# Sixteen row gathers of a recommendation tower moved from the first pass of layer 1 into the small picks

## The chip, the cores and the metric

One core of a Trainium2 chip runs the whole program. The metric is the device time of one launch in microseconds, the median of several runs. The engines are named as in the profile: PE (TensorE), DVE (VectorE), ACT (ScalarE), POOL (GpSimd), SP (SyncE); each has its own instruction queue, and they wait for each other through semaphores.

## The reference

For 2048 samples, 32 embedding tables (64 columns each; 1000, 1250, 12500 or 125000 rows) are looked up, each row is summed over its 64 columns, and the 496 products of two different sums go with 16 dense features into a three-layer perceptron:

```python
    def _L0_rec_ref(x):
        s = jnp.sum(x, axis=-1)
        return s[:, ROW] * s[:, COL]
    e = jnp.stack([tbl_0[ids[:, 0]], ..., tbl_31[ids[:, 31]]], axis=1)
    z = _L0_rec_ref(e)
    h = jnp.concatenate([z.reshape(z.shape[0], -1), dense_ctx], axis=1)
    h = jnp.maximum(h @ W_top1 + b_top1, 0.0)      # 512 -> 512
    h = jnp.maximum(h @ W_top2 + b_top2, 0.0)      # 512 -> 256
    y = h @ W_top3                                 # 256 -> 1
```

## The kernel before, in words

The batch is 16 tiles of 128 samples, in four groups (g = 0 to 3) of four tiles. Only sums of rows are needed, so most tables are never gathered: DVE sums every row of a table, and PE picks the right sum of each sample with a one-hot matrix product. There are three kinds of tables:

- 21 small tables (1000 or 1250 rows). PE makes distances between ids and row numbers (L780, L784, signal `dist_done`), ACT turns them into 0/1 indicators (L426, signal `hot_done`), and PE multiplies them with the row sums: one "small pick" (`small_pick`, L803) of 33 products for each of the 16 tiles. Each pick raises the semaphore `picked` by one. DVE takes each pick out of PSUM (`small_take`, L558, signal `taken`); PSUM holds two picks at a time.
- 5 middle tables (12500 rows). SP streams them into five slots, DVE sums them (`mid_sum`, L572 and L575), and after the first pass PE picks (`mid_pick`, L817) and DVE takes (`mid_take`, L591) the sums, five for a group. Of the first two tables, the second half of the columns is added to the first half in SBUF by an accumulating DMA, issued by POOL (`add_half_rows`, L367).
- 6 tables whose rows are gathered by POOL, one indirect DMA for each table f and tile, 128 rows of 256 bytes each. `four(f, g)` (L370) issues the four of a group. Tables f = 0 and 1 (`NFIRST` = 2) are needed in the first pass, and land in `rows`; tables f = 2 to 5 are needed in the second pass, and land in `rows_last`: group 0 in `feat_rows`, group 1 in `prods` (free when the early products of the small tables are done, `zE_ready` 2), groups 2 and 3 in the slots (free when the middle tables are summed).

The 512 inputs of layer 1 are split. The early half needs small tables and f = 0, 1 alone. In the **first pass**, for each group, PE transposes the early half (L831), ACT copies it (L453), and PE runs four blocks m of layer 1 (L854); each block raises `h_done` by one, 16 in all, and ACT keeps it (L460). Then come the five middle picks of group 0, and the **second pass**: per group the late half of layer 1, and layer 2 (L867), with the picks of the next group between.

The order on each engine is written out by hand; only semaphores hold one engine against another. POOL's order in front of the second pass is: gathers of f = 0, 1 for g = 0, 1; the two accumulating DMAs; gathers of f = 0, 1 for g = 2, 3; gathers of f = 2 to 5 for g = 0, then g = 1, then g = 2 and 3. DVE's `early_group(2)` and `early_group(3)` read the rows of f = 0, 1 of their group (L601); `late_z(g)` reads those of f = 2 to 5.

Of the kernel before, what the change touches and what calls it, by code (L numbers as in the profile page):

```python
# [19 lines left out]
GROUPS = 4  # L20
GT = TILES // GROUPS
# [9 lines left out]
NFIRST = 2  # L31
# [100 lines left out]
def pieces(k):  # L132

    return sum(len(SLOTS_OF[i]) for i in range(k))
# [28 lines left out]
def l1_done(u):  # L163

    return MT1 * (u + 1) if u < GROUPS else MT1 * GROUPS + (MT1 + MT2) * (u - GROUPS) + MT1


def dlrm_tower(nc, dense, ids, qconst, hotc, maskc, small, mids, big, w1, b1, w2, b2, w3, out):
    ctx = ExitStack()
    with ctx:  # L170
# [6 lines left out]
        def sem(name):  # L177
            return ctx.enter_context(nc.semaphore(name))
# [117 lines left out]
        picked = sem("picked")  # L296
# [6 lines left out]
        h_done = sem("h_done")  # L303
# [9 lines left out]
        @block.sync  # L313
        def _(sp):
            sp.dma_start(ids_sb[:, :, :], ids).then_inc(d_ids, 16)
            sp.dma_start(q_sb[:, :], qconst).then_inc(d_q, 16)
            for c in range(CHUNKS):
                sp.dma_start(lot[:, c * SLOT:(c + 1) * SLOT],
                             small[:, c * SLOT:(c + 1) * SLOT]).then_inc(d_small[c], 16)
            for k in ADDED:  # L320
                sp.dma_start(slots[:, SLOTS_OF[k][0], :], mids[k][:, 0, :]).then_inc(d_mid[k][0], 16)
            sp.dma_start(dense_sb[:, :, :], dense).then_inc(d_dense, 16)
            sp.dma_start(b1_sb[:, :], b1).then_inc(d_vec, 16)
            sp.dma_start(w1_sb[:, :, :], w1).then_inc(d_w1, 16)
            sp.dma_start(w2_sb[:, :, :], w2).then_inc(d_w2, 16)

            def mid_half(k, i):
                sp.dma_start(slots[:, SLOTS_OF[k][i], :], mids[k][:, i, :]).then_inc(d_mid[k][i], 16)


            places = [(k, i) for k in range(NMID) for i in range(len(SLOTS_OF[k]))]
            for n, (k, i) in enumerate(places):
                if n == NSLOT - 1:
                    sp.wait_ge(featT_done, len(FEAT_BANKS))
                if n >= NSLOT:
                    sp.wait_ge(mid_summed, n - NSLOT + 1)
                if k not in ADDED:
                    mid_half(k, i)
            sp.wait_ge(mid_summed, pieces(NMID))
            sp.dma_start(b2_sb, b2).then_inc(d_last, 16)  # L340
            sp.dma_start(w3_sb, w3).then_inc(d_last, 16)
            sp.wait_ge(y_made, TILES)
            sp.dma_start(out, y_sb[:, :]).then_inc(d_out, 16)
            sp.wait_ge(d_out, 16)

        @block.gpsimd
        def _(pool):
            pool.memset(ident[:, :], 0.0).then_inc(ident_zero, 1)
            pool.memset(identb[:, :], 0.0).then_inc(ident_zero, 1)
            pool.wait_ge(ident_zero, 2)  # L350
            for m in (identb, ident):
                pool.affine_select(out=m[:, :], in_=m[:, :], compare_op=ALU.not_equal, fill=1.0, base=0,
                                   pattern=[[-1, P]], channel_multiplier=1).then_inc(ident_ready, 1)
            pool.wait_ge(d_ids, 16)

            def gather(f, t):

                pool.indirect_dma_start(  # L358
                    out=rows[:, f, t, :] if f < NFIRST else rows_last[t // GT][:, f - NFIRST, t % GT, :], out_offset=None, in_=big[f],
                    in_offset=bass.IndirectOffsetOnAxis(  # L360
                        ap=ids_sb[:, t, NSTREAM + f:NSTREAM + f + 1].bitcast(U32), axis=0),
                ).then_inc(d_big[f][t // GT], 16)

            def add_half_rows(k):

                pool.wait_ge(d_mid[k][0], 16)
                pool.dma_start(slots[:, SLOTS_OF[k][0], :], mids[k][:, 1, :], accum_op=ALU.add,  # L367
                               max_dma_last_dim=2 * SLOT).then_inc(d_added[k], 16)

            def four(f, g):  # L370
                for t in range(g * GT, (g + 1) * GT):
                    gather(f, t)


            four(0, 0)
            pool.wait_ge(featT_done, len(FEAT_BANKS))
            four(1, 0)
            pool.wait_ge(dist_done, 24)
            four(0, 1)
            pool.wait_ge(dist_done, 33)  # L380
            four(1, 1)
            for k in ADDED:
                add_half_rows(k)

            pool.wait_ge(picked, SMALL_PICKS)
            step = 0
            for g in (2, 3):
                for f in range(NFIRST):
                    if step:
                        pool.wait_ge(h_done, step)  # L390
                    four(f, g)
                    step += 2
            for g in range(GROUPS):
                if g == 1:

                    pool.wait_ge(zE_ready, 2)
                if g == 2:

                    pool.wait_ge(mid_summed, pieces(NMID))
                    step = l1_done(GROUPS - 1) + 1  # L400
                for f in range(NFIRST, NBIG):
                    pool.wait_ge(h_done, step if g >= 2 else min(step, l1_done(GROUPS - 1)))
                    four(f, g)
                    step += 1 + (f - NFIRST) % 2
        @block.scalar
        def _(act):
            n = 0
# [609 lines left out]
```

## Time and profile before

| | us |
|---|---|
| median of 3 runs | 225.39 (224.86 to 225.43) |
| the profiled execution, whole | 227.09 |
| its span, first to last instruction | 225.3 |
| PE busy | 162.3 (72%) |
| DVE busy | 132.4 (59%) |
| POOL busy | 96.3 (43%) |
| ACT busy | 75.4 (33%) |

The whole execution is 1.8 us longer than its span. The stages, by the span's clock: distances up to about 31 us, small picks to 61.5, first pass to 112, middle picks of group 0 to 134, second pass to the end. "remote", "issue" and "another core or an unknown queue" are the profile's words for a wait whose end it can't put down to an instruction that finished just then.

### The profile page before, as it was taken

How to read it: one execution, taken by the hardware profiler on the slowest of the kernel's cores; microseconds unless marked ns; L12 is line 12 of the kernel's file. 1: busy time of each engine (PE TensorE's matmuls, PEld its weight loads, DVE VectorE, ACT ScalarE, POOL GpSimd, SP SyncE). 2: the span in 40 equal slices, each digit the busy share in tenths (PEclk: the TensorE clock that was granted, in tenths of full speed). 3: DMA queues.
4: the chain of work that ended last, by engine and by line, in shares of the span. 5: the costliest groups of instructions: out<-in, count | busy, mean ns of one | idle time of the engine just before them, and what ended most of it. 6: DMA issues, size and time to landing. Idle time of an engine off the chain costs nothing.

```text
span 225.3 us, 3228 instructions
## 1 busy us (share of the span) xinstructions
PE 162.3 (72%) x1200; PEld 98.4 (44%) x1200; DVE 132.4 (59%) x373; ACT 75.4 (33%) x139; POOL 96.3 (43%) x106
## 2 busy tenths in 40 slices
PE   0297985974889778547920217978959699999993
PEld 0144244853745233113520113636726386578482
DVE  1799932687799998960030162518534392986533
ACT  2299953681147434323300002314113142222220
POOL 1704676000077757656577600575717576000000
PEclk9999557697999999965995555896979979999998
DMA  7999999999815992121111100010101111000000
GB/s 178 427 412 425 393 386 414 318 309 243 183 22 153 384 357 60 23 70 17 22 26 27 25 4 0 19 26 17 23 12 26 23 24 23 1 3 0 0 0 1
DMA packets 6878, 28.60 MB, mean 127 GB/s; under 512 B 2192, under 2 KB 2800, under 8 KB 5200
## 3 DMA queue, kind: packets, MB, share of 16 engines
q1 hardware_dynamic: 3024, 21.58, 24.7%
q0 software_dynamic: 3616, 6.36, 13.8%
q10 hardware_dynamic: 224, 0.47, 0.7%
q8 instruction: 9, 0.15, 0.2%
q14 instruction: 5, 0.04, 0.1%
HBM read 28.40 MB, written 0.01 MB: 126 GB/s over the span
## 4 chain that ended last, share of the span: by engine, by line
PE 50%; another core or an unknown queue 18%; DVE 12%; issue 10%; ACT 9%; DVEq 0%; ACTq 0%
PE psH L854 22%; PE psH L867 8%; PE psL L803 5%; PE psD L780 5%; PE psL L817 4%; DVE unread L591 4%; ACT area L426 3%; PE psZ L831 2%; ACT mask_z L453 2%; PE psD L784 2%; ACT hotm L426 1%; DVE prods L558 1%; PE psD L790 1%; ACT feat_rows L416 1%
## 5 line engine op out<-in xcount | busy, mean ns | idle before, releaser
L854 PE MATMUL psH<-mask_z,w_sb 128*128 128x512 f32 x128 | 66.6, 650 | 8.4 <-ACT mask_z L453 6.0
L358 POOL DMA_INDIRECT rows<-in_big,ids_sb x32 | 31.6, 986 | 46.3 <-PE psL L803 23.8
L358 POOL DMA_INDIRECT slots<-in_big,ids_sb x32 | 30.8, 962 | 31.0 <-PE psH L854 18.0
L591 DVE SCALAR_TENSOR_TENSOR unread<-q_sb,lom,psL 128x98 bf16<-128x98 f32 x80 | 20.2, 314 | 37.4 <-remote 21.4
L854 PEld LDWEIGHTS psH<-mask_z,w_sb 128*128 128x128 f32 x128 | 25.1, 206 | 34.4 <-issue 22.2
L867 PE MATMUL psH<-w_sb,lot 128*128 128x256 f32 x128 | 32.6, 410 | 2.6 <-DVE lot L686 2.6
L867 PEld LDWEIGHTS psH<-w_sb,lot 128*128 128x128 f32 x128 | 25.6, 208 | 7.5 <-DVE lot L686 3.2
L453 ACT ACTIVATE mask_z<-psZ 128x512 f32<-128x512 f32 x16 | 9.5, 594 | 47.6 <-PE psZ L831 30.7
L817 PE MATMUL psL<-msums,hotm 128*128 128x98 bf16 x80 | 13.4, 220 | 14.3 <-issue 12.3
L780 PE MATMUL psD<-featAT,hotc_sb 96*128 96x512 bf16 x44 | 19.5, 534 | 2.1 <-ACT mask_z L426 1.1
L831 PE MATMUL psZ<-ident,area 128*128 128x128 f32 x64 | 10.9, 298 | 14.0 <-issue 7.6
L485 ACT ACTIVATE lot<-lot 128x512 f32<-128x512 f32 (+1 forms) x20 | 10.5, 544 | 29.8 <-DVE lot L686 28.1
L686 DVE TENSOR_TENSOR lot<-psH,lot 128x512 f32<-128x512 f32 (+1 forms) x20 | 11.3, 582 | 15.6 <-PE psH L854 10.0
L575 DVE TENSOR_REDUCE msums<-slots 128x49 f32<-128x3136 f32 x6 | 20.4, 3411 | 0.0
L460 ACT ACTIVATE lot<-psH,b_sb 128x512 f32<-128x512 f32 x16 | 11.0, 687 | 25.3 <-PE psH L854 14.6
L358 POOL DMA_INDIRECT feat_rows<-in_big,ids_sb x16 | 15.1, 946 | 9.2 <-remote 5.2
L358 POOL DMA_INDIRECT prods<-in_big,ids_sb x16 | 15.1, 943 | 7.0 <-issue 4.6
L817 PEld LDWEIGHTS psL<-msums,hotm 128*128 128x128 bf16 x80 | 8.4, 105 | 19.5 <-issue 17.1
L426 ACT ACTIVATE hotm<-psD 128x512 bf16<-128x512 f32 x20 | 11.8, 592 | 14.4 <-PE psD L790 6.7
L831 PEld LDWEIGHTS psZ<-ident,area 128*128 128x128 f32 x64 | 8.1, 150 | 19.4 <-issue 10.7
L558 DVE TENSOR_TENSOR prods<-psL,mask_z 128x376 f32<-128x376 f32 x16 | 8.5, 548 | 13.7 <-PE psL L803 6.8
L700 DVE TENSOR_TENSOR slots<-psH,slots 128x512 f32<-128x512 f32 x8 | 5.5, 690 | 15.8 <-remote 9.1
(66 smaller groups left out, 255.2 us busy)
## 6 DMA issues: line engine op xcount, KB each, us to landing
slots<-in_mid SPq DMA_DIRECT2D x8, 1568.0 KB, 35.5
lot<-in_small SPq DMA_DIRECT2D x4, 1568.0 KB, 13.8
slots<-in_mid POOLq DMA_DIRECT2D x2, 1568.0 KB, 23.5
w_sb<-in_w SPq DMA_DIRECT2D x1, 1024.0 KB
rows<-in_big,ids_sb POOLq DMA_INDIRECT x32, 6.3
w_sb<-in_w SPq DMA_DIRECT2D x1, 512.0 KB
slots<-in_big,ids_sb POOLq DMA_INDIRECT x32
hotc_sb<-in_hotc ACTq DMA_DIRECT2D x1, 384.0 KB
```

The source lines that it names most:

```text
L358: pool.indirect_dma_start(out=rows[:, f, t, :] if f < NFIRST else rows_last[t // GT][:, f - NFIRST, t % GT, :], out_offset=None, in_=big[f ...
L426: act.activation(dst, src, ACT.Relu, bias=1.0, scale=-1.0).then_inc(hot_done, 1)
L453: act.activation(zT[:, u % 2, c, :], psZ[:, 0, :], ACT.Copy).then_inc(zT_copied, 1)
L575: v.reduce_sum(msums[:, k, i * QM // 2:(i + 1) * QM // 2], r.rearrange("p (r d) -> p r d", d=D), axis=AX.X).then_inc(mid_summed, 1)
L591: last = v.scalar_tensor_tensor(out=unread[:, n % 2, t, :], in0=iota, scalar=lom[:, tile, k:k + 1], in1=psL[:, n % 2, t * QM:(t + 1) * QM] ...
L686: v.tensor_tensor(h1T[:, g % 2, m, b], psH[:, n % 2, b], h1part[:, g, m, b], ALU.add).then_inc(h1_added, 1)
L780: t_.matmul(o, hotc_sb[:, i * P:(i + 1) * P], featAT[:, g * GB:(g + 1) * GB], start=True, stop=True).then_inc(dist_done, 1)
L803: last = t_.matmul(psL[:, n % 2, c0:c1], hots[g][:, k, t * P:(t + 1) * P], parts[i][:, c0:c1], start=(i == 0), stop=(i == 2))
L817: last = t_.matmul(psL[:, n % 2, t * QM:(t + 1) * QM], hotm[:, j % HOT_RING, t * P:(t + 1) * P], mparts[k][i], start=(i == 0), stop=(i == 2))
L831: last = t_.transpose(psZ[:, 0, t * P:(t + 1) * P], z[:, t, c * P:(c + 1) * P], ident[:, :])
L854: last = t_.matmul(psH[:, n % 2, :], w1_sb[:, k0 + c, m * P:(m + 1) * P], zT[:, u % 2, c, :], start=(c == 0), stop=(c == KE - 1))
L867: last = t_.matmul(psH[:, n % 2, t * H2:(t + 1) * H2], h1T[:, g % 2, c, b:b + P], w2_sb[:, c, :], start=(c == 0), stop=(c == MT1 - 1))
```

## The change

The four fours of f = 0, 1 for g = 2, 3 no longer wait for all 16 small picks, and then for 2, 4 and 6 blocks of the first pass. They wait for 3, 7, 11 and 15 small picks. The fours of f = 2 to 5 of group 0 now wait for 16 picks and then for 2, 4 and 6 blocks (before: 8, 9, 11 and 12); those of group 1 wait for 8, 9, 11 and 12 blocks (before: 14, 15, 16 and 16). Groups 2 and 3 keep their waits. No instruction is added or removed beside waits.

```diff
             for k in ADDED:
                 add_half_rows(k)
 
+            for n, (g, f) in enumerate(((2, 0), (2, 1), (3, 0), (3, 1))):
+                pool.wait_ge(picked, 3 + GT * n)
+                four(f, g)
             pool.wait_ge(picked, SMALL_PICKS)
             step = 0
-            for g in (2, 3):
-                for f in range(NFIRST):
-                    if step:
-                        pool.wait_ge(h_done, step)
-                    four(f, g)
-                    step += 2
             for g in range(GROUPS):
                 if g == 1:
                     pool.wait_ge(zE_ready, 2)
                 if g == 2:
                     pool.wait_ge(mid_summed, pieces(NMID))
                     step = l1_done(GROUPS - 1) + 1
                 for f in range(NFIRST, NBIG):
-                    pool.wait_ge(h_done, step if g >= 2 else min(step, l1_done(GROUPS - 1)))
+                    if step:
+                        pool.wait_ge(h_done, step if g >= 2 else min(step, l1_done(GROUPS - 1)))
                     four(f, g)
-                    step += 1 + (f - NFIRST) % 2
+                    step += 2 if g == 0 else 1 + (f - NFIRST) % 2
```

On POOL, behind the two accumulating DMAs (L367), stand the fours of f = 0, 1 into `rows` for groups 2 and 3, and the first four into `feat_rows` (f = 2, group 0). Before:

```order
20 L367 DMA slots<-in_mid 128x2x1568 [waits d_mid1_0]
21 L358 DMA rows<-in_big,ids_sb 128x64 [waits picked]
22 L358 DMA rows<-in_big,ids_sb 128x64 x3
23 L358 DMA rows<-in_big,ids_sb 128x64 [waits h_done]
24 L358 DMA rows<-in_big,ids_sb 128x64 x3
25 L358 DMA rows<-in_big,ids_sb 128x64 [waits h_done]
26 L358 DMA rows<-in_big,ids_sb 128x64 x3
27 L358 DMA rows<-in_big,ids_sb 128x64 [waits h_done]
28 L358 DMA rows<-in_big,ids_sb 128x64 x3
29 L358 DMA feat_rows<-in_big,ids_sb 128x64 [waits h_done]
```

In the changed kernel, the same place on POOL:

```order
20 L367 DMA slots<-in_mid 128x2x1568 [waits d_mid1_0]
21 L358 DMA rows<-in_big,ids_sb 128x64 [waits picked]
22 L358 DMA rows<-in_big,ids_sb 128x64 x3
23 L358 DMA rows<-in_big,ids_sb 128x64 [waits picked]
24 L358 DMA rows<-in_big,ids_sb 128x64 x3
25 L358 DMA rows<-in_big,ids_sb 128x64 [waits picked]
26 L358 DMA rows<-in_big,ids_sb 128x64 x3
27 L358 DMA rows<-in_big,ids_sb 128x64 [waits picked]
28 L358 DMA rows<-in_big,ids_sb 128x64 x3
29 L358 DMA feat_rows<-in_big,ids_sb 128x64 [waits picked]
```

The instructions and their order are the same; what moved is the semaphore that lets each four go. Everything behind them on POOL moves up with them.

## Rows read from the trace of the kernel before

**Rows 1.** The page: engines' busy time; the span in 40 slices.
```profile
PE 162.3 (72%) x1200; PEld 98.4 (44%) x1200; DVE 132.4 (59%) x373; ACT 75.4 (33%) x139; POOL 96.3 (43%) x106
...
PEclk9999557697999999965995555896979979999998
DMA  7999999999815992121111100010101111000000
```

**Rows 2.** The page: the chain that ended last, shares by engine.
```profile
PE 50%; another core or an unknown queue 18%; DVE 12%; issue 10%; ACT 9%; DVEq 0%; ACTq 0%
```

**Rows 3.** Stages: length; busy (xcount) of PE, PEld, DVE, ACT, POOL; clock, DMA share, GB/s.
```profile
36.50:61.50 25.00, 19.55 (x498) 15.70 (x498) 17.54 (x35) 12.06 (x24) 1.43 (x2) 0.80 1.02 286
61.50:77.50 16.00, 15.17 (x49) 7.09 (x47) 15.79 (x19) 8.72 (x15) 12.21 (x12) 1.00 0.49 165
77.50:103.00 25.50, 14.38 (x45) 6.47 (x44) 20.53 (x20) 9.06 (x15) 16.08 (x17) 0.90 0.41 134
...
112.00:134.00 22.00, 3.31 (x54) 2.73 (x51) 5.41 (x42) 0.44 (x1) 12.75 (x14) 0.64 0.12 22
134.00:142.00 8.00, 6.24 (x23) 3.57 (x24) 3.34 (x11) 1.19 (x2) 0.00 (x0) 0.50 0.00 0
...
191.00:225.00 34.00, 30.87 (x162) 21.03 (x162) 20.54 (x86) 6.47 (x12) 0.00 (x0) 0.99 0.01 2
```

**Rows 4.** The chain, 112 to 134 us: start, length, what.
```profile
113.32 2.74 another core or an unknown queue
...
117.12 8.82 another core or an unknown queue
...
127.01 4.63 another core or an unknown queue
...
131.91 1.76 DVE unread L591 x15
```

**Rows 5.** Timeline (start, length, instruction, [idle before]): third middle pick, third take.
```profile
113.96 0.20 PE L817 MATMUL psL<-mlast,hotm 128*128 128x98 bf16 x1
...
125.97 0.32 DVE L591 SCALAR_TENSOR_TENSOR unread<-q_sb,lom,psL 128x98 bf16<-128x98 f32 x1 [8.85 <-remote]
```

**Rows 6.** Timeline of ACT at the start of the small picks.
```profile
36.81 2.06 ACT L426 ACTIVATE lot<-psD 128x512 bf16<-128x512 f32 x4 [5.43 <-remote]
```

**Rows 7.** Gathers (L358) alone, 19 to 36.5 us: length, POOL busy, clock, DMA, GB/s.
```profile
19.00:36.50 17.50, 11.61 (x12) 0.70 1.01 403
```

**Rows 8.** Timeline of POOL: first or last DMA of a run of them.
```profile
35.30 2.62 POOL L367 DMA_DIRECT2D slots<-in_mid  x2
61.74 1.07 POOL L358 DMA_INDIRECT rows<-in_big,ids_sb  x1 [23.82 <-PE psL L803]
...
81.35 0.94 POOL L358 DMA_INDIRECT rows<-in_big,ids_sb  x1 [0.30 <-issue]
84.08 0.94 POOL L358 DMA_INDIRECT feat_rows<-in_big,ids_sb  x1 [1.79 <-remote]
...
109.06 0.94 POOL L358 DMA_INDIRECT prods<-in_big,ids_sb  x1 [2.47 <-PE psH L854]
...
127.78 0.94 POOL L358 DMA_INDIRECT prods<-in_big,ids_sb  x1 [0.30 <-issue]
```

**Rows 9.** Timeline of DVE: takes of the small picks 3, 7, 11 and 15.
```profile
39.08 0.55 DVE L558 TENSOR_TENSOR prods<-psL,mask_z 128x376 f32<-128x376 f32 x1 [1.22 <-PE psL L803]
...
45.28 0.55 DVE L558 TENSOR_TENSOR prods<-psL,mask_z 128x376 f32<-128x376 f32 x1 [0.71 <-PE psL L803]
...
55.03 0.55 DVE L558 TENSOR_TENSOR prods<-psL,mask_z 128x376 f32<-128x376 f32 x1 [0.79 <-PE psL L803]
...
60.67 0.55 DVE L558 TENSOR_TENSOR prods<-psL,mask_z 128x376 f32<-128x376 f32 x1 [0.62 <-PE psL L803]
```

**Rows 10.** Timeline of DVE: first middle sum; gathered rows of group 3.
```profile
66.36 3.41 DVE L572 TENSOR_REDUCE msums<-slots 128x98 f32<-128x3136 f32 x1
...
87.30 0.42 DVE L601 TENSOR_REDUCE s<-rows 128x4 f32<-128x256 f32 x1 [0.94 <-issue]
```

## The prediction

> **What bounds the kernel now.** I read the page first, then the chain of waits, then the stages, and last the timelines around the gathers. PE is the busiest engine, at 72% [rows 1], and the chain that ended last is half PE; but 18% of it is time that the profile gives to "another core or an unknown queue", and 10% more to "issue" [rows 2]. With one core running there is no other core. 18% of 225.3 us is about 40 us in which the chain stands still, and the question is where these lie.
>
> The stages tell. From 191 us on, with no gather on POOL, PE is busy 30.87 of 34 us. From 112 to 134, with POOL gathering, PE is busy 3.31 of 22 us, DVE 5.41, ACT 0.44: nobody works, and the DMA engines are 12% used [rows 3]. This stretch holds the five middle picks of group 0, a ping-pong between PE and DVE, and the chain through it has three standstills, 2.74, 8.82 and 4.63 us, 16.2 in all [rows 4]. The shape of one: PE's third pick started its last product at 113.96, and nothing of PE's stood before it, but DVE, which waits for that pick alone, took it at 125.97, after 8.85 us of "remote" idleness [rows 5]. So what is late is the signal from PE to the others, not the work. The last two takes, which found their picks ready, took 2.0 us: 1.76 in the chain's last piece, and 0.24 for the first instruction, which is not in it [rows 4].
>
> Where does this happen? POOL gathers without a pause from 109.06 to 127.78 (sixteen, into `prods`) [rows 8], and the standstills lie from 113.3 to 131.6. The same kind of idleness is in front of ACT at the start of the small picks, 5.43 us up to 36.81, just as POOL ends a run of gathers and issues the two accumulating DMAs at 35.30 [rows 6, 8]. From 77.5 to 103 PE is busy 14.38 of 25.5 us with 17 gathers on POOL. From 36.5 to 61.5, where POOL issues nothing beside the rest of the accumulating DMAs, PE is busy 19.55 of 25 us while it alternates with DVE [rows 3]. The one stretch that speaks against the pattern is 61.5 to 77.5: twelve gathers, and PE busy 15.17 of 16 us. So my reading is: signals of PE can come late while gathers are issued, not always, and where PE and DVE hand each product to and fro, each late one is paid in full. What the mechanism is, the trace doesn't tell.
>
> **The change part by part.**
>
> *When each four goes.* Picks 3, 7, 11 and 15 are taken at 39.08, 45.28, 55.03 and 60.67 [rows 9]. A gather follows the last after 0.94 + 0.30 us [rows 8], so a four is 5.0 us. POOL is free of the accumulating DMAs at 35.30 + 2.62 = 37.9 and then waits. The fours of f = 0, 1 run at about 39 to 44, 45 to 50, 55 to 60 and 61 to 66. Group 0's sixteen follow at 66 to 86 (before 84 to 107) and, their blocks being done by then or nearly, group 1's at 86 to 107 (before 109 to 129). The last gather ahead of the second pass thus ends near 107 where it ended at 128.7, and in front of the middle picks, not in them.
>
> *Middle picks (gain).* Without gathers beside them, the five takes follow each other at the rate of the last two, 1.0 us each, which with a short hand-over for each pick I put at 5.7 us. Now the first take ends at 113.32 and the last at 131.91 + 1.76 = 133.7 [rows 4], so the five last 21.4 us. The difference is -15.7 us. If they kept every standstill (because gathers aren't what makes signals late), the gain is 0; those are the bounds.
>
> *Clock behind them (gain).* After the idle stretch, 134 to 142 ran at a granted clock of 0.50, the lower level of 1.2 GHz, and PE was busy 6.24 us there [rows 3]. PE would come out of a stretch with less idleness. At the upper level half of that would be saved, 3.1 us; at worst nothing. I take -1, since five picks still alternate with takes.
>
> *First pass (loss).* Between 77.5 and 107 there were 20 gathers, and now there are 23, since POOL's own waits (1.79 and 2.47 us were such) [rows 8] mostly go. PE's idle time from 77.5 to 103 is 11.1 us beside 17 gathers [rows 3], 0.65 us each, so three more are 2 us; the bounds are 0, as from 61.5 to 77.5, and 3.5, at the rate of the middle picks below. I take +2.
>
> *Small picks (loss).* This is the term that the trace does not show: gathers beside small picks. Each of the 16 picks is handed to DVE and back, as the middle picks are. The low bound is the stretch from 61.5 to 77.5: twelve gathers, no standstill, 0. The high bound is the stretch of the middle picks: 16.2 us of standstill for its 14 gathers [rows 3, 4], 1.16 us each, so 18.5. The nearest in time, tables and destination are the 12 of f = 0, 1 from 19 to 36.5 and the 12 from 61.5 to 77.5, with one standstill of 5.43 us among them [rows 3, 6, 7]: 0.23 us for a gather, 3.6 us for sixteen. Because hand-overs are dense here, I take +4.
>
> *Transfers.* The gathers now share the DMA engines with the streams of the middle tables: the share from 36.5 to 61.5 is 1.02, at 286 GB/s [rows 3]. Sixteen gathers bring 16 x 128 x 256 B = 0.52 MB, 1.8 us at that rate. What is late then is the first middle sum; DVE starts it at 66.36 without any idle time [rows 10], and the DMA engines are all but idle from 62 to 67 (slice 11 is a 1) [rows 1], so some 4 us cover it: cost 0. If that cover were gone, it would be 1.8 us on DVE, whose first-pass sums end by 99, well ahead of 112. The Trainium skill ("DMA: Bandwidth & Descriptors", "Issuing engines are not separate DMA queues") says that DMAs of all issuers run on the same 16 engines and interleave, which speaks against putting gathers here. By that rule alone the change would cost at most those 1.8 us and gain nothing; the standstills, which lie where the DMA share is 0.12, aren't explained by it.
>
> *What waits for the gathers.* DVE reads rows of group 3 at 87.30 after 0.94 us of waiting [rows 10]; that wait goes. PE isn't waiting for it, so I count 0. The added waits on `picked` hold only gathers behind them; the first reader of those is DVE after 77 us.
>
> *Sum.* -15.7 - 1 + 2 + 4 = -10.7 us. The profiled execution's span of 225.3 becomes 214.6, its whole 227.1 becomes 216.4; the median of the runs was 1.7 us under the profiled execution, so I forecast **215 us**.
>
> **The rivals.** Differences under 0.3% (0.7 us) can't be told from no change here.
>
> 1. *The forecast*, 212 to 219: chance 0.45.
> 2. *Gain in full*: small picks pay nothing (as the twelve from 61.5 on), and the first pass stays as it was: -15.7 - 1 = -16.7, so 209; 207 with the whole 3.1 us of the clock, 211 with +2 in the first pass. For it: one standstill beside 24 early gathers. Against: POOL's run without a pause from 55 to 107. Chance 0.15.
> 3. *The standstills move along*: small picks pay 9 to 15 us for what the middle picks save. -16.7 + 2 + 12 = -2.7 in its middle: 220 to 226. For it: the idleness up to 36.81 lay right beside picks. Chance 0.17, of which 0.05 is within the 0.3%.
> 4. *It doesn't do what it seems to*: signals are late in the middle picks whatever POOL does; only waits of POOL change. 225, chance 0.08, of which 0.05 within.
> 5. *Slower*: each four beside the small picks holds up a pick by more than what a gather cost beside the middle picks. It decides from (16.7 - 2) / 16 = 0.92 us a gather; at the high bound it is -16.7 + 18.5 + 2 to 3.5 = +4 to +5, so 229 to 231, and from 226 with less. Chance 0.15; with what of cases 3 and 4 falls above, 0.20.
>
> **The numbers.** Time 215. The range is 207 to 229: all of cases 1 to 4 and the lower part of 5; about 0.1 is left out above and little below. The likeliest case's own range is 212 to 219. Faster: 0.45 + 0.15 + 0.10 = 0.70. Same: 0.10. Slower: 0.20.
>
> **What the profile of the changed kernel would show.** Right: no gather between 107 us (or the end of the first pass) and the first block of the second; the takes of group 0's middle picks about 1.1 us apart, with no "remote" idleness; the share of the unknown queue in the chain down from 18% to about 12%. The small-pick stage, 36.5 to 61.5 before, no more than 4 us longer. Wrong: "remote" idleness in front of takes (L558) or indicators (L426) inside the small picks, adding up to over 10 us; a first pass that ends 5 us or more later than 112 by the span's clock; or standstills in the middle picks with POOL idle, which would end my reading of the cause.

## The result and the profile after

| | before | changed |
|---|---|---|
| median of the runs timed together, us | 225.12 (223.36 to 227.41, 10 runs) | 220.96 (218.09 to 223.13, 10 runs) |
| profiled execution, whole / span, us | 227.09 / 225.3 | 218.78 / 217.0 |

The ratio is 0.978, with an interval of 0.9733 to 0.9827: the kernel is faster by 1.7 to 2.7%, and whether by more than 2% isn't settled. I had forecast 215 us. The profiled execution of before lies 2.0 us above its median, that of the changed kernel 2.2 us below, so the traces differ by 8.3 us and the medians by 4.2. What follows about stages is an account of the 8.3; each kernel was traced once.

The page of the changed kernel, busy time, slices and shares of the chain, as in [rows 1, 2] (the lines of the changed kernel are 1 lower than before's: L557 is the take L558, L802 the pick L803):

```profile
PE 165.0 (76%) x1200; PEld 98.7 (45%) x1200; DVE 131.9 (61%) x373; ACT 75.6 (35%) x139; POOL 96.2 (44%) x106
...
PEclk9999555858555999889979985999999679999999
...
PE 44%; another core or an unknown queue 20%; DVE 17%; ACT 11%; issue 5%; DMA 2%; SPq 0%; DVEq 0%; ACTq 0%
```

The work is the same; the profile still gives a fifth of the chain to the unknown queue. To see where, I cut both traces at the same events: first and last take of the small picks, first and last take of the middle picks of group 0. Columns: stretch, length, busy time (xcount) of PE, PEld, DVE, ACT, POOL; granted clock, DMA share, GB/s. Before:

```profile
36.50:62.00 25.50, 20.00 (x500) 15.91 (x499) 18.04 (x35) 12.06 (x24) 1.68 (x3) 0.80 1.00 281
62.00:112.30 50.30, 38.40 (x119) 17.62 (x120) 35.84 (x39) 20.39 (x34) 33.49 (x35) 0.90 0.38 124
112.30:133.60 21.30, 3.01 (x47) 2.43 (x44) 5.03 (x40) 0.14 (x1) 12.45 (x14) 0.64 0.12 22
133.60:225.30 91.70, 78.72 (x414) 52.73 (x414) 49.52 (x226) 20.74 (x38) 30.78 (x32) 0.89 0.07 12
```

Changed:

```profile
36.50:71.40 34.90, 24.94 (x500) 17.95 (x497) 18.08 (x35) 12.08 (x24) 14.56 (x16) 0.61 0.78 218
71.40:122.20 50.80, 38.07 (x118) 17.29 (x119) 35.86 (x37) 20.44 (x34) 32.67 (x34) 0.93 0.38 123
122.20:127.10 4.90, 2.63 (x49) 2.12 (x45) 4.85 (x40) 0.20 (x1) 0.00 (x0) 1.00 0.00 0
127.10:217.00 89.90, 76.46 (x414) 51.26 (x414) 49.39 (x226) 20.72 (x38) 30.76 (x32) 0.92 0.07 13
```

The middle picks fell from 21.3 to 4.9 us, with no gather beside them. The small picks (from the first take, at 36.8 before and 36.5 now, to the last) rose from 25.2 to 34.9 us. Fifteen of the sixteen moved gathers start beside them (38.97 to 71.24), the last at 72.49. The first pass (+0.5) and all behind the middle picks (-1.8) hardly moved. Sum: -0.3 + 9.7 + 0.5 - 16.4 - 1.8 = -8.3.

The chain of the changed kernel, pieces of the small picks (start, length, what), which answers to [rows 4]:

```profile
39.27 3.21 another core or an unknown queue
...
48.18 3.16 another core or an unknown queue
...
60.40 3.90 another core or an unknown queue
...
70.40 1.89 issue
```

The same on DVE's timeline (start, length, engine, line, operation; in brackets the idle time before it and its releaser): an undisturbed take, and three others. Behind it POOL's timeline beside the first two, and the last product of the pick that DVE takes at 42.50:

```profile
38.72 0.55 DVE L557 TENSOR_TENSOR prods<-psL,mask_z 128x376 f32<-128x376 f32 x1 [1.22 <-PE psL L802]
42.50 0.55 DVE L557 TENSOR_TENSOR prods<-psL,mask_z 128x376 f32<-128x376 f32 x1 [3.23 <-remote]
...
51.36 0.55 DVE L557 TENSOR_TENSOR prods<-psL,mask_z 128x376 f32<-128x376 f32 x1 [3.19 <-remote]
...
64.32 0.55 DVE L557 TENSOR_TENSOR prods<-psL,mask_z 128x376 f32<-128x376 f32 x1 [3.92 <-remote]
```

```profile
38.97 1.07 POOL L358 DMA_INDIRECT rows<-in_big,ids_sb  x1 [1.46 <-PE psL L802]
40.35 1.00 POOL L358 DMA_INDIRECT rows<-in_big,ids_sb  x1 [0.31 <-issue]
41.66 0.95 POOL L358 DMA_INDIRECT rows<-in_big,ids_sb  x1 [0.30 <-issue]
42.91 0.94 POOL L358 DMA_INDIRECT rows<-in_big,ids_sb  x1 [0.30 <-issue]
47.86 0.94 POOL L358 DMA_INDIRECT rows<-in_big,ids_sb  x1 [4.01 <-PE psL L802]
```

```profile
40.19 0.17 PE L802 MATMUL psL<-wlast,area 128*128 128x16 bf16 x1
```

One standstill for each four: three begin 0.3 us behind the first gather of their four, the last (which the profile calls "issue", and which lies mostly behind the last take, 70.84 to 71.39) 1.7 us behind, and all end while their four is being issued. The pick was done by 40.4 and was taken at 42.50. An undisturbed take waits 1.2 us too, while PE makes the pick; what is late is the 2 us above that.

So the length of a standstill in the chain isn't the loss: PE may be at work in a part of it. A better measure is the time from the end of a pick's last product to its take, where DVE has nothing else to do. It is 0.04 us for an undisturbed take. In the changed kernel four of the sixteen takes are late by that measure, by 2.14, 1.94, 2.90 and 1.38 us (picks done at 40.36, 49.42, 61.42 and 69.46, taken at 42.50, 51.36, 64.32 and 70.84): 8.4 of the 9.7 us. PE's granted clock was lower as well (0.61 in this stage against 0.80), and the same products took 24.9 us of busy time instead of 20.0; the late takes leave about 1.3 us for that and all else.

### The profile page after: what moved, and what is told of

It reads as the page before. It is cut to its first block, busy times and chain, and to the rows that moved or that the text cites. A ratio compares the mean times of both kernels' runs of the same rounds, so it can differ in the third digit from the quotient of the medians.

```text
span 217.0 us, 3228 instructions
## 1 busy us (share of the span) xinstructions
PE 165.0 (76%) x1200; PEld 98.7 (45%) x1200; DVE 131.9 (61%) x373; ACT 75.6 (35%) x139; POOL 96.2 (44%) x106
## 3 DMA queue, kind: packets, MB, share of 16 engines
q0 software_dynamic: 3616, 6.36, 14.0%
## 4 chain that ended last, share of the span: by engine, by line
PE 44%; another core or an unknown queue 20%; DVE 17%; ACT 11%; issue 5%; DMA 2%; SPq 0%; DVEq 0%; ACTq 0%
PE psH L853 18%; PE psH L866 11%; DVE unread L590 5%; PE psD L779 4%; PE psL L802 4%; ACT area L425 3%; PE psL L816 3%; ACT lot L459 3%; PE psZ L830 2%; DMA q_sb<-in_qconst 2%; DVE prods L557 2%; ACT mask_z L452 1%; ACT hotm L425 1%; DVE lot L685 1%
## 5 line engine op out<-in xcount | busy, mean ns | idle before, releaser
L853 PE MATMUL psH<-mask_z,w_sb 128*128 128x512 f32 x128 | 64.7, 634 | 8.5 <-ACT mask_z L452 5.5
L358 POOL DMA_INDIRECT rows<-in_big,ids_sb x32 | 30.8, 964 | 38.1 <-PE psL L802 17.0
L358 POOL DMA_INDIRECT slots<-in_big,ids_sb x32 | 30.8, 961 | 32.7 <-PE psH L853 18.4
L853 PEld LDWEIGHTS psH<-mask_z,w_sb 128*128 128x128 f32 x128 | 24.4, 200 | 33.7 <-issue 19.7
L866 PE MATMUL psH<-w_sb,lot 128*128 128x256 f32 x128 | 32.1, 404 | 3.1 <-DVE lot L685 2.0
L866 PEld LDWEIGHTS psH<-w_sb,lot 128*128 128x128 f32 x128 | 25.2, 203 | 8.1 <-DVE lot L685 2.8
L557 DVE TENSOR_TENSOR prods<-psL,mask_z 128x376 f32<-128x376 f32 x16 | 8.5, 548 | 23.4 <-remote 17.2
L779 PE MATMUL psD<-featAT,hotc_sb 96*128 96x512 bf16 x44 | 21.0, 574 | 2.0 <-ACT mask_z L425 1.0
L459 ACT ACTIVATE lot<-psH,b_sb 128x512 f32<-128x512 f32 x16 | 11.0, 687 | 22.7 <-remote 10.7
L358 POOL DMA_INDIRECT prods<-in_big,ids_sb x16 | 15.1, 944 | 8.3 <-issue 4.5
L358 POOL DMA_INDIRECT feat_rows<-in_big,ids_sb x16 | 15.8, 990 | 6.4 <-issue 4.6
L425 ACT ACTIVATE hotm<-psD 128x512 bf16<-128x512 f32 x20 | 11.8, 592 | 14.3 <-PE psD L789 9.3
L425 ACT ACTIVATE lot<-psD 128x512 bf16<-128x512 f32 x22 | 11.8, 602 | 10.8 <-remote 5.4
L802 PE MATMUL psL<-both,lot 128*128 128x40 bf16 (+2 forms) x176 | 9.5, 192 | 7.3 <-issue 3.7
L816 PE MATMUL psL<-msums,hotm 128*128 128x98 bf16 x80 | 12.4, 212 | 3.2 <-issue 2.0
```

What stands on the lines that cost most here:

```text
L358: pool.indirect_dma_start(out=rows[:, f, t, :] if f < NFIRST else rows_last[t // GT][:, f - NFIRST, t % GT, :], out_offset=None, in_=big[f ...
L425: act.activation(dst, src, ACT.Relu, bias=1.0, scale=-1.0).then_inc(hot_done, 1)
L459: act.activation(h1part[:, u, m, :], psH[:, (MT1 * u + m) % 2, :], ACT.Identity, bias=b1_sb[:, m:m + 1]).then_inc(part_copied, 1)
L779: t_.matmul(o, hotc_sb[:, i * P:(i + 1) * P], featAT[:, g * GB:(g + 1) * GB], start=True, stop=True).then_inc(dist_done, 1)
L802: last = t_.matmul(psL[:, n % 2, c0:c1], hots[g][:, k, t * P:(t + 1) * P], parts[i][:, c0:c1], start=(i == 0), stop=(i == 2))
L816: last = t_.matmul(psL[:, n % 2, t * QM:(t + 1) * QM], hotm[:, j % HOT_RING, t * P:(t + 1) * P], mparts[k][i], start=(i == 0), stop=(i == 2))
```

## The experiments

**The two theories.** *Late signals*: while POOL issues gathers, completion signals of PE reach the others late. *Rivals*: the gathers' transfers, POOL's writes, or the number of gathers in flight hold things up; or the standstills belong to the place in the program and not to the gathers. The first four kernels split the change, then come those that ask what in a gather does it, and then those that ask what makes it dear. In the diffs, `...` stands for lines left out.

All runs in one table. Lengths are those of the profiled executions: small picks (first to last take), first pass (to the first take of the middle picks), those takes, and all behind them. "Median" is of all executions. The kernel before was timed again beside each set of kernels: 224.15 us beside the first four, 225.23 beside g1_none to g1_sp_plain, 224.8 beside sixteen to paced_all, 225.5 beside the last three.

| kernel | small | first pass | middle | behind | median | ratio (interval) |
|---|---|---|---|---|---|---|
| before | 25.2 | 50.3 | 21.3 | 91.7 | | |
| changed | 34.9 | 50.8 | 4.9 | 89.9 | 220.96 | 0.978 (0.9733 to 0.9827) |
| picks_part | 35.3 | 66.5 | 5.8 | 90.6 | 235.41 | 1.0518 (1.0433 to 1.0603) |
| pass_part | 24.9 | 67.6 | 4.9 | 90.9 | 226.70 | 1.0139 (1.0048 to 1.023) |
| quiet_picks | 24.5 | 62.4 | 4.8 | 99.8 | 229.70 | 1.0269 (1.0162 to 1.0375) |
| singles | 30.0 | 47.3 | 5.4 | 89.2 | 212.02 | 0.9468 (0.9363 to 0.9574) |
| g1_none | 24.8 | 47.1 | 4.9 | 91.2 | 208.68 | two executions |
| g1_pool_fill | 24.7 | 47.2 | 4.9 | 90.5 | 206.44 | 0.9157 (0.9003 to 0.9311) |
| g1_pool_plain | 24.8 | 50.9 | 4.8 | 89.9 | 205.86 | two executions |
| g1_sp_plain | 24.9 | 49.7 | 4.9 | 90.7 | 208.36 | 0.9242 (0.9106 to 0.9378) |
| sixteen | 43.6 | 45.6 | 5.3 | 91.7 | 223.62 | 0.9868 (0.981 to 0.9925) |
| pairs | 29.2 | 48.7 | 5.7 | 90.4 | 212.62 | 0.9441 (0.9343 to 0.9539) |
| paced_pass | 30.1 | 46.7 | 5.8 | 89.6 | 213.62 | 0.9537 (0.9436 to 0.9637) |
| paced_all | 30.0 | 48.0 | 5.7 | 83.0 | 209.78 | 0.9328 (0.9208 to 0.9447) |
| fill_between | 27.6 | 65.0 | 4.8 | 88.2 | 227.67 | 1.0124 (1.0027 to 1.0221) |
| late_rest | 29.9 | 41.1 | 4.8 | 94.8 | 211.56 | 0.9386 (0.932 to 0.9451) |
| g1_thin | 24.6 | 49.7 | 21.0 | 91.4 | 225.24 | 0.9994 (0.9947 to 1.0041) |

### Parts of the change

**picks_part**: only the fours of f = 0, 1 move; group 0 and 1 keep before's waits. Against the changed kernel:

```diff
-            step = 0
+            step = 8
...
-                    step += 2 if g == 0 else 1 + (f - NFIRST) % 2
+                    step += 1 + (f - NFIRST) % 2
```

> Only the first part of the change: the sixteen gathers of f = 0, 1 for groups 2 and 3 go beside the small picks; those of groups 0 and 1 keep the waits of before. Theory A (a signal of PE comes late while POOL issues gathers, and is paid in full where PE and DVE take turns): the small picks pay again about 9 us, and the middle picks keep their standstills of about 16 us, so slower than before, 231 to 235. Rival B (gathers beside the small picks cost little, and the longer picks of the changed kernel come from something else, such as a denser POOL queue): within 2 us of before. Rival C (what counts is the number of gathers before the second pass, not their place): same as before, 225.

Measured: 235.41 us, slower than before by 5%. The small picks paid their 10 us here too. What no theory of mine had expected is one standstill of 30.4 us in front of the middle picks. The chain there:

```profile
108.05 0.02 issue
108.07 0.04 DVE mlast L579
108.11 30.40 another core or an unknown queue
138.50 0.03 issue
138.53 0.05 DVE unread L589
```

PE's timeline: the last product ahead, and the next, which waits for DVE:

```profile
111.28 0.20 PE L815 MATMUL psL<-mlast,hotm 128*128 128x98 bf16 x1
139.71 0.24 PE L815 MATMUL psL<-msums,hotm 128*128 128x98 bf16 x1 [28.23 <-DVE unread L589]
```

PE had both of its picks ready at 111.5 and DVE took the first at 138.53. In between POOL issued gathers 1.25 us apart, 32 in one run from 93.52, the last at 132.22, since every wait of theirs was met by then:

```profile
93.52 0.94 POOL L358 DMA_INDIRECT feat_rows<-in_big,ids_sb  x1 [19.45 <-PE psH L852]
...
132.22 0.94 POOL L358 DMA_INDIRECT prods<-in_big,ids_sb  x1 [0.30 <-issue]
```

PE's first pick was done at 110.9 already, so of the 30.4 us 27.6 are lateness and the rest is PE's work. Here a signal stayed late for as long as the gathers went on without a pause, and longer.

**pass_part**: the gathers of f = 0, 1 stay in the first pass, groups 0 and 1 move up behind them.

```diff
+            pool.wait_ge(picked, SMALL_PICKS)
             for n, (g, f) in enumerate(((2, 0), (2, 1), (3, 0), (3, 1))):
-                pool.wait_ge(picked, 3 + GT * n)
+                if n:
+                    pool.wait_ge(h_done, 2 * n)
                 four(f, g)
-            pool.wait_ge(picked, SMALL_PICKS)
```

> Only the second part: all gathers of f = 0, 1 for groups 2 and 3 wait for the 16 small picks as before, those of groups 0 and 1 have the early waits of the change, so POOL gathers nearly without a pause from 62 to about 122 us. Theory A: small picks as before (end at 62), first pass as long as before (50 us, end at 112), and the last eight or so gathers still run into the middle picks, which then stand still for 4 to 12 us instead of 16: 213 to 220. Rival B (the gain of the change comes from the gathers beside the small picks): same as before, 225. Rival C: same as before.

Measured: 226.70 us, in neither expected range. Small picks and middle picks are both clean (24.9, 4.9), but the first pass takes 67.6 us beside one run of 40 gathers, 61.2 to 111.8 us. Its standstills in the chain:

```profile
80.14 3.12 another core or an unknown queue
83.97 6.99 another core or an unknown queue
94.38 9.88 another core or an unknown queue
104.97 2.09 another core or an unknown queue
107.68 7.79 another core or an unknown queue
```

**quiet_picks**: pass_part, and the last twelve gathers of group 1 wait until the middle picks are over.

```diff
+                    if g == 1 and f == NFIRST + 1:
+                        pool.wait_ge(picked, SMALL_PICKS + NMID)
```

> As the kernel with the second part alone, but the last twelve gathers of group 1 wait until the five middle picks of group 0 are done, so that neither small nor middle picks of group 0 have a gather beside them. Theory A: small picks as before, middle picks in 5 us instead of 21, and the twelve gathers cost a standstill or two of 3 us in the second pass instead: 207 to 213, faster than the changed kernel. Rival B: not faster than the changed kernel, 220 or more.

Measured: 229.7 us. It kept gathers away from the small picks and group 0's middle picks, but its first pass took 62.4 us (50.3 before) beside a run of 36 gathers, and it lost 8 us more behind, where the chain has 10.21 us of standstill at 138.38 beside a run of sixteen (127.4 to 147.3). "Keep gathers out of the picks" alone, which was my theory, isn't enough: how long a run is let go counts too.

**singles**: the changed kernel, but each gather beside the small picks waits for a pick of its own (the first three start together).

```diff
-                pool.wait_ge(picked, 3 + GT * n)
-                four(f, g)
+                for i in range(GT):
+                    if n or i >= 2:
+                        pool.wait_ge(picked, GT * n + i + 1)
+                    gather(f, g * GT + i)
```

> The changed kernel with its sixteen gathers beside the small picks let go one for each pick instead of in fours. If a standstill of some 3 us belongs to the start of each run of gathers (one for each four, as the changed kernel's trace suggests), sixteen starts give sixteen, up to 40 us more: 240 to 260. If it belongs to the time that POOL spends issuing (20 us in both), the picks cost the same 9 us: 219 to 223. If a single gather is too short to hold anything up, the picks are as before the change: 211 to 214.

Measured: 212.02 us. The small picks take 30.0 us, 4.9 less than in fours, and the chain has no piece of the unknown queue in them. There are late takes even so, which the chain puts down to PE: 1.9 us at the third of the sixteen and 0.1 to 1.2 us at eight others.

At the end of the first pass a piece of the unknown queue stays in the chain, 11.20 us at 102.71. PE is at work for most of it. The first product of PE's second middle pick, and DVE's take of the first, which needs that first pick alone:

```profile
110.52 0.21 PE L818 MATMUL psL<-msums,hotm 128*128 128x98 bf16 x1
...
113.94 0.32 DVE L592 SCALAR_TENSOR_TENSOR unread<-q_sb,lom,psL 128x98 bf16<-128x98 f32 x1 [11.00 <-remote]
```

The first pick was done at 110.7, so the take is 3.3 us late, beside a run of sixteen gathers (91.54 to 111.26).

### What in a gather does it

These four, and g1_thin further down, change group 1's sixteen gathers of the kernel before, those beside the middle picks. The rows that group 1 then reads are not the right ones.

**g1_none** leaves them out:

```diff
-                    four(f, g)
+                    if g != 1:
+                        four(f, g)
```

> The kernel before without the sixteen gathers of group 1 that run beside its middle picks (left out; DVE sums what stands in their place, so the output is not the reference's). Theory A (PE's signals are held up while POOL issues indirect DMAs, until POOL pauses): the five middle picks take 5 to 6 us instead of 21, no standstill in them: 208 to 211. Rival D (the standstills belong to the middle picks, whatever POOL does): 225.

Measured: 208.68 us, of two executions (206.53 and 210.83); middle picks 4.9 us. So 16.4 us of the middle picks belong to the gathers.

**g1_pool_fill** puts a POOL fill of 128x1024 in the place of each, 951 ns, as long as a gather's 944:

```diff
+                            pool.memset(prods[:, 0:n_last], 0.0).then_inc(filled, 1)
+                            pool.wait_ge(filled, (f - NFIRST) * GT + t + 1)
```

> The kernel before with the sixteen gathers of group 1 replaced by sixteen fills of 1024 columns on POOL (the output is not the reference's): POOL as busy as before, but it issues no DMA. Theory A: middle picks 5 to 6 us, no standstill, 208 to 212. Rival E (any POOL work holds up PE's signals): middle picks about 21 us, 225.

Measured: 206.44 us, middle picks 4.9 us. The fills, and the first take after PE's first pick, which comes without delay:

```profile
107.33 7.00 POOL L406 MEMSET prods<- 128x1024 f32 x7
...
108.52 0.32 DVE L597 SCALAR_TENSOR_TENSOR unread<-q_sb,lom,psL 128x98 bf16<-128x98 f32 x1 [9.72 <-PE psL L826]
```

POOL being busy, or writing the same tile, isn't the cause.

**g1_pool_plain** moves the same bytes by sixteen plain DMAs that POOL issues:

```diff
+                            pool.dma_start(rows_last[1][:, f - NFIRST, t - GT, :],
+                                           big[f][t * P:(t + 1) * P, :]).then_inc(d_big[f][1], 16)
```

> The kernel before with the sixteen gathers of group 1 replaced by sixteen plain DMAs of the same 128 x 256 bytes, issued by POOL too (consecutive rows of the tables, so the output is not the reference's). Theory A in the form that any DMA issued by POOL holds up signals: standstills of 8 to 16 us, 218 to 226. If only indirect DMAs do it: middle picks 5 to 6 us, 208 to 212.

Measured: 205.86 us. They are issued back to back, 541 ns each, until 115.96, beside picks taken from 112.17 to 117.0, without a standstill (the trace is of the longer of its two executions, 208.72 us):

```profile
107.17 0.58 POOL L405 DMA_DIRECT2D prods<-in_big  x1 [3.43 <-remote]
108.00 7.96 POOL L405 DMA_DIRECT2D prods<-in_big  x15 [0.25 <-issue]
```

They went through the same DMA queue in as many packets as the gathers had. The queue's line on the pages of before, g1_none and g1_pool_plain (packets, MB, share of the 16 engines):

```profile
q0 software_dynamic: 3616, 6.36, 13.8%
q0 software_dynamic: 3104, 5.84, 13.5%
q0 software_dynamic: 3616, 6.36, 14.2%
```

So neither that queue nor the number of its packets makes the standstills.

**g1_sp_plain** lets SP issue them:

```diff
+                for t in range(GT, 2 * GT):
+                    sp.dma_start(rows_last[1][:, f - NFIRST, t - GT, :],
+                                 big[f][t * P:(t + 1) * P, :]).then_inc(d_big[f][1], 16)
```

> The same sixteen plain DMAs of group 1, issued by SP instead of POOL behind the same waits (the output is not the reference's). If the transfers themselves (their packets of 256 bytes, their completions) hold up PE's signals: standstills as before, 220 to 226. Theory A (it is POOL's issuing): middle picks 5 to 6 us, no standstill, 208 to 212.

Measured: 208.36 us, sixteen DMAs from 106.80 to 115.68, middle picks 4.9 us. Bytes into the same place, from either queue, cost the picks nothing.

**g1_thin** keeps the indirect DMAs, but each fetches one value of 4 bytes for each sample in place of a row of 256:

```diff
-                    four(f, g)
+                            pool.indirect_dma_start(
+                                out=rows_last[1][:, f - NFIRST, i, 0:1], out_offset=None, in_=big[f].rearrange("r (d one) -> (r d) one", one=1),
...
```

> The kernel before with the sixteen gathers of group 1 fetching one value of 4 bytes for each sample in place of a row of 256 bytes (so the output is not the reference's): as many indirect DMAs and descriptors, 1/64 of the bytes. If the issuing of indirect DMAs holds up PE's signals: middle picks of group 0 take 15 to 22 us, 220 to 226. If the bytes do: 5 to 6 us, 206 to 210.

Measured: 225.24 us, ratio 0.9994; middle picks 21.0 us. With 1/64 of the bytes the standstills are all there: 3.73 us, 8.89 (here named "issue") and 3.23.

```profile
111.83 3.73 another core or an unknown queue
...
116.62 8.89 issue
...
126.55 3.23 another core or an unknown queue
```

Together: it is the indirect DMAs that POOL issues, not the data, not POOL's time, not another kind of DMA. What in an indirect DMA does it (reading the indices, say, or going to scattered addresses) these kernels don't separate.

### What makes it dear

**sixteen**: all sixteen are let go at pick 3.

```diff
-                pool.wait_ge(picked, 3 + GT * n)
+                if n == 0:
+                    pool.wait_ge(picked, 3)
```

> The changed kernel with all sixteen gathers of f = 0, 1 for groups 2 and 3 let go at the third small pick, one run of sixteen instead of four fours. Theory F (a signal of PE that is held up stays so until POOL pauses its gathers; what counts is the length of a run without a wait of POOL's on PE): one standstill of 15 to 20 us inside the small picks, longer than the four together (12 us): 222 to 230. Rival G (each gather holds up signals for a fixed share of its own time): the same as the changed kernel, 219 to 223. Rival H (each start of a run costs some 3 us, whatever its length): one standstill of 3 us, 210 to 214.

Measured: 223.62 us; small picks 43.6 us, 8.7 more than in fours, in three standstills and not in the one that I expected. DVE's takes:

```profile
42.38 0.55 DVE L558 TENSOR_TENSOR prods<-psL,mask_z 128x376 f32<-128x376 f32 x1 [3.19 <-remote]
52.46 0.55 DVE L558 TENSOR_TENSOR prods<-psL,mask_z 128x376 f32<-128x376 f32 x1 [7.72 <-remote]
61.68 1.20 DVE L558 TENSOR_TENSOR prods<-psL,mask_z 128x376 f32<-128x376 f32 x2 [8.67 <-remote]
```

Three idle times of 19.6 us in all; the last ends at 61.68, behind the last of the gathers let go, which ended at 58.7.

**pairs**: two are let go at every second pick.

```diff
+                for i in range(GT):
+                    if i % 2 == 0:
+                        pool.wait_ge(picked, GT * n + i + 2)
+                    gather(f, g * GT + i)
```

> The changed kernel with the sixteen gathers in eight pairs, at picks 2, 4, to 16. Theory F: between one gather for each pick and fours: small picks 5 to 9 us longer than without gathers, 212 to 219. Rival H: eight starts, 24 us longer, 230 or more.

Measured: 212.62 us, small picks 29.2 us: the times can't be told from singles.

**paced_pass**: singles, and the gathers of groups 0 and 1 two for each block of the first pass.

```diff
+                            if k >= 2 and k % 2 == 0:
+                                pool.wait_ge(h_done, k // 2)
+                            gather(f, g * GT + i)
```

> The kernel with one gather for each small pick, and in the first pass two gathers for each block of layer 1 (32 gathers, 16 blocks) in place of fours at every second block. Theory F: the 11.2 us standstill at the end of the first pass, beside a run of sixteen gathers, shrinks to 2 to 4 us, as POOL has to wait for the very signals that it holds up: 203 to 209. Rival G: as the kernel it is made from, 211 to 214.

Measured: 213.62 us, no better than singles, and outside the 203 to 209 of my theory. ACT keeps PE's last block at 106.7, earlier than singles' 114.5, and the first middle pick is done at 106.5, but DVE takes it at 113.2, 6.7 us late (in the chain, the end of a piece of 10.62 us at 102.58).

**paced_all**: two gathers for each block in both passes.

```diff
+                        if k >= 2 and k % 2 == 0:
+                            pool.wait_ge(h_done, k // 2 + (g >= 2))
+                        gather(f, g * GT + i)
```

> As the kernel before, and in the second pass too two gathers for each of PE's blocks, 17 to 32, in place of fours. Theory F: the standstills of the second pass (11 us in the kernel with one gather for each small pick) shrink to 5 or less: 197 to 204. Rival G: no gain over the kernel before. A second rival: the rows of groups 2 and 3 come too late for DVE with this pace, and PE waits for them: slower than the kernel before by 2 to 6 us.

Measured: 209.78 us (204.91 to 212.77), ratio 0.9328 (0.9208 to 0.9447), above the 197 to 204 of my theory. It is the lowest median here with all of the work, but its interval overlaps those of singles, pairs, paced_pass and late_rest. Behind the middle picks it takes 83.0 us where the others take 88 to 100; that trace is of its shortest execution, 4.9 us below its median, so how much of this the others have isn't shown. Two pieces of the unknown queue stay in its chain, 11.87 us at 102.49, at the end of which the first middle pick is taken 5.2 us late, and 3.56 at 175.66. ("The kernel before" in the expectation is paced_pass.)

**fill_between**: the changed kernel, with two POOL fills of 800 columns between the gathers of each of the four fours, so that within a four they start about 2.8 us apart with no wait on PE among them.

```diff
+                for i in range(GT):
+                    if i:
+                        for _ in range(2):
+                            pool.memset(rest[:, :], 0.0).then_inc(rested, 1)
+                            rests += 1
+                            pool.wait_ge(rested, rests)
+                    gather(f, g * GT + i)
```

> The changed kernel with two fills of 800 columns on POOL (about 1.7 us, into a buffer of their own) between the gathers of each four beside the small picks; the waits on PE stay one for each four. If a pause between indirect DMAs is what lets a held-up signal through, whatever POOL does in it: the small picks last about 30 us, as with one gather for each pick, and 211 to 216 in all. If POOL must wait for PE for it to help: 35 us or more, as in fours (the run of each four now lasts 10 us), 221 to 227.

Measured: small picks 27.6 us, 2.4 more than with no gather beside them. The fills make POOL late, so that only ten of its sixteen gathers start in that stage: 0.24 us each, where it was 0.65 in fours (9.7 us, fifteen gathers), 0.27 in pairs (4.0, fifteen) and 0.30 alone (4.8, sixteen). So distance alone is enough there; a wait on PE isn't needed. The sixteen end at 78.4, and the next 28 gathers find their waits met and run without a pause to 113.3. The first pass takes 65.0 us, as in pass_part, and the kernel isn't faster than before (227.67 us, from 223.72 to 230.17), outside both expected ranges.

**late_rest**: paced_all, but group 1's last ten gathers wait for the middle picks, and the rest is spread evenly over the blocks behind.

```diff
+                        if k == 22:
+                            pool.wait_ge(picked, SMALL_PICKS + NMID)
+                        at = k // 2 if k < 22 else 16 + (k - 22) * 16 // 41
```

> The kernel paced on PE's blocks throughout, with the last ten gathers of group 1 held until the five middle picks of group 0 are done, and the 42 gathers left then spread over PE's blocks 16 to 32. Theory F (the 11.9 us standstill in front of the middle picks comes from the run of fourteen gathers whose waits were already met): it shrinks to 3 us or less, 200 to 204, faster than paced_all. Rival: the second pass, with ten gathers more, takes back what the middle picks give: 208 to 212.

Measured: 211.56 us. The late take at the end of the first pass is gone (the first middle pick is taken 0.04 us behind its end) and the first pass takes 41.1 us, the least of all; behind the middle picks, with 42 gathers there, it takes 94.8, 11.8 more than paced_all. Moved, not saved: this is the rival's range, not my theory's.

## Why the prediction was right and wrong

**The cause: right, and shown.** "What is late is the signal from PE to the others" while POOL gathers. g1_none takes the standstills of the middle picks away, g1_pool_fill, g1_pool_plain and g1_sp_plain show that neither POOL's time nor the transfers make them, and g1_thin that indirect DMAs with hardly any data do. This also settles the fourth rival. The transfer rule that I weighed from the Trainium skill ("DMA: Bandwidth & Descriptors", "Issuing engines are not separate DMA queues"), by which nothing could be gained, does not describe this cost: 16 plain DMAs with the same bytes are free in the picks, 16 thin indirect ones are not.

**Middle picks, -15.7: right.** Measured -16.4; the five picks are taken about 1 us apart, as forecast.

**Clock behind them, -1: right in size, less so in place.** The rows of the first 8 us behind the middle picks, before and changed:

```profile
133.60:141.60 8.00, 5.84 (x18) 3.17 (x19) 3.31 (x14) 1.19 (x2) 0.00 (x0) 0.50 0.00 0
127.10:135.10 8.00, 5.45 (x18) 2.91 (x19) 3.31 (x14) 1.19 (x2) 0.00 (x0) 0.59 0.00 0
```

PE gains 0.4 us there. Over all that lies behind the middle picks its busy time fell from 78.7 to 76.5 us, at a mean clock of 0.92 instead of 0.89, and the stretch is 1.8 us shorter.

**First pass, +2: too high.** It measured +0.5, and PE's idle time rose from 11.9 to 12.7 us; I had counted three more gathers between 77.5 and 107 us, but what starts in the stage as a whole is 33 gathers, against 34 before. But pass_part shows how little margin there was: with 40 gathers in one run the same stage takes 17 us more. In the changed kernel one run of sixteen reaches into it, and then POOL pauses for 0.5 to 2.3 us after each four.

**Small picks, "I take +4": the step that failed.** It measured +9.7. I priced a gather by a row from stretches where PE, DVE and ACT seldom wait for each other, 0.23 us, and not by the stretch of the same hand-over, 1.16 us [rows 3, 4]. The measured price is 9.7 / 16 = 0.61 us, between the two. The cause that I had named was right; this term of the sum was too small. The deeper error is that I took it for a price per gather at all. The same sixteen cost 4.0 us in pairs, 4.8 alone, 9.7 in fours, and 18.4 in one run: the price goes with how close and how long they follow each other. My high bound, 18.5, was the price of one run, which is what stands beside the middle picks; fours lie in between. So it ended in the third rival, "the standstills move along", which had 9 to 15 us for this term and 220 to 226 for the time. Two of my three signs of being wrong came with it: 10.3 us of "remote" idleness in front of takes in the small picks, and a first pass that ended at 122.2 instead of 112. The third, standstills in the middle picks with POOL idle, didn't.

**From the profile to the median: off by 3.9 us.** The sum gave -10.7 us and a whole of 216.4; the profiled execution took 218.78, 2.4 more. The rest of the 6.3 us between the sum's 214.7 and the median of 220.96 is that I carried over the 1.7 us by which before's runs lay under its profiled execution, while the changed kernel's median lies 2.2 us above its own. Its runs spread over 5 us. Which stage is longer in the others, their one trace can't tell.

**Share of the unknown queue, 12%: wrong.** It is 20%. Standstills in the small picks (10.3 us) took the place of those in the middle picks (16.2), and in the first pass there are seven pieces between 82.71 and 114.15 that add up to 17.0 us, where before had four with 8.2. The stage grew by 0.5 us only: the share isn't a measure of time lost. With singles it is 10.8% and with paced_all 7.6%.

**What stays open.** What inside the chip holds the signal. Why no chain has a piece of the unknown queue in the first 11 us of the first pass, even beside gathers without a pause (pass_part: from 61.5 to 80.1). And why, at the same hand-over from the first pass to the middle picks and beside runs of 14 to 16 gathers, the first take is 3.3 us late in singles, 6.0 in pairs, 6.7 in paced_pass and 5.2 in paced_all (27.6 in picks_part, beside 32); in the changed kernel and late_rest, with no gather there, it is on time. Nor is it shown what ends a standstill: some end inside a run of gathers, that of picks_part only after the run's last.

## What to carry to other kernels

Where a chain stands still with nobody at work and the profile puts it down to an unknown queue, look at what GpSimd issues just then: here indirect DMAs made TensorE's signals late, and plain DMAs and fills didn't. Space them, one or two for each step of the engine they run beside, by waits that are met late and not long before (one take was 27.6 us late beside a run of 32), and let no more of them run beside dense hand-overs than must; a burst that is merely moved pays again where it lands (9.7 of the 16.4 us saved here). And price such a cost from a stretch with the same hand-overs and the same burst length, by the time from an engine's end to the reader's start, not by the profile's share for the unknown queue.

## What the runs showed of the hardware

- A finished pick was taken 27.6 us late (PE done with it at 110.9, DVE's take at 138.53) beside 32 indirect DMAs of 0.94 us, 0.30 us apart; an undisturbed take starts 0.04 us behind the pick's end.
- The cost of sixteen indirect DMAs beside the small picks: 4.0 to 4.8 us in pairs or alone, 9.7 in fours, 18.4 in one run. Ten that start mostly 2.8 us apart cost 2.4.
- It doesn't depend on their bytes: 256 or 4 a row, 21.3 and 21.0 us for the same five picks. Sixteen plain DMAs by POOL (541 ns each), sixteen by SP, or sixteen POOL fills (951 ns each) leave them at 4.8 to 4.9 us; the sixteen by POOL have the same queue and number of packets as the indirect ones (q0, 3616 in all).
